# A new order for the start of the second layer: batch statistics, hidden tiles and weight splits on five engines

## The chip, the cores and the metric

The kernel runs on one core of a Trainium2 chip. The metric is the device time of one execution in microseconds. A core has TensorE (matrix products, written PE), VectorE (DVE), ScalarE (ACT), GpSimd (POOL) and SyncE (SP), which here only issues transfers. Each engine works through its own instructions in program order and waits on semaphores for the others. A result of TensorE lies in one of eight banks until another engine has taken it out.

## The reference

Two layers over x of 4 batches x 256 tokens x 256 features. Each layer adds an attention and a feed-forward part of the layer norm of x to x. Layer 0 has attention over 16 memory keys and two real ones, and a product with ternary weights. Layer 1 is what the change touches:

```
xn = layernorm(x)
q, k, v = xn @ w_qkv.T      # 32 query heads, 4 key heads, 64 wide
q, k = rope(q), rope(k)
x1 = softmax(causal(q @ k.T) / 8) @ v @ w_o.T
h  = gelu(ln(xn) @ ternary(w_fc).T * scale)      # 1024 wide
x2 = ln(h) @ ternary(w_proj).T * scale
out = x + x1 + x2
```

## The kernel before

**Arithmetic.** Products of layer 1 run on pairs of a high and a low part: ScalarE copies a value to the rounded type (`..._hi`), VectorE or GpSimd subtracts that from the full value (`..._lo`), and TensorE multiplies hi by hi, lo by hi and hi by lo. Attention weights are split the same way in 18 units (`weights_hi` on ScalarE, L460, `weights_lo` on GpSimd, L607), each into 128 x 512 elements; projections wait for the count of finished units (`w_lo`).

**From layer 0 to layer 1 (some 30 to 45 us).** For each batch b of 256 tokens TensorE computes `ffn_0(b)` (8 matmuls, L1070) and `attention_0(b)` (L1077) into one bank, VectorE adds that to x (`add0`, L819) and takes the statistics (`stats1`, L822), GpSimd takes the root (`batch_root`, L611), ScalarE or GpSimd normalises (`normal1`, `y1`), TensorE turns the tokens (`turn_tokens`), ScalarE copies out the high part (`tokens_hi`, L472), VectorE the low part (`tokens_lo`, L841; count `y1_lo`). `hidden_scale` (L833) is three tiny VectorE operations for a scale of two token tiles. `rounded` (L768) is the first half of making weights ternary, `sign` (L403) on ScalarE the second; `sum_up(2)` on TensorE gives the mean that `rounded(nat_proj)` needs.

**Steps 0 to 9 (some 40 to 95 us).** The feed-forward part of layer 1 goes over 8 tiles of 128 tokens. Tile t passes `fc(t)` on TensorE (L1126), `gelu(t)` on ScalarE (L496), `hidden_stats(t)` on VectorE (L863), `tile_root(t)` on GpSimd (L672), `hidden_T(t, half)` on TensorE, `hidden_hi` on ScalarE (L503), `hidden_lo` on VectorE (L881), `proj(t)` on TensorE (L1150) into bank 5 and `ffn_add(t)` on VectorE (L887), which frees bank 5. In step s TensorE does hidden_T(s-1), fc(s), turn_tokens(s+1) if there is one, proj(s-2), and a fill. A fill projects half of a group of query heads, or keys, or values of a batch (L1191, L1207); ScalarE copies it to `raw` (L489), SyncE turns halves of it by four transfers into `turned`, GpSimd applies rope in two products (L657, L659) and three sums (L667 to L669), SyncE places the result in qT or kT. Fills with rope are numbered as blocks: block 0 is the keys of batch 0, block 4 the second half of group 1's queries, filled in slot 0.

**Slots (some 90 us to the end).** 96 slots of scores, softmax and attention follow, one per unit of heads, with further fills between. The first two stand in steps 8 and 9 (`SLOTS_AT`): scores on TensorE, maxima on VectorE (L909), probabilities on ScalarE (L514). ScalarE copies a fill of a slot to `raw` behind that slot's probabilities.

The order on every engine is written out by hand. HI_IN says up to which unit ScalarE has split weights after each step.

## Time and profile before

| | |
|---|---|
| median of 3 runs | 387.27 us (385.73 to 387.32) |
| the profiled execution | 387.27 us, span 385.5 us |
| PE busy | 363.8 us (94%) |
| DVE busy | 306.7 us (80%) |
| POOL busy | 279.3 us (72%) |
| ACT busy | 249.9 us (65%) |
| TensorE's granted clock | 1.000 |

The span goes from the first instruction to the last. Busy time of PE is modelled, as matmuls are pipelined. Instructions are told by their line and by out<-in.

### The profile page before, as it was taken

The page shows a single profiled execution, that of the slowest core. Times are in us where ns is not written, and L with a number is a line of the kernel's source. Part 1 is how long each engine was busy: PE and PEld are TensorE (multiplying, and loading weights), DVE is VectorE, ACT ScalarE, POOL GpSimd, SP SyncE. Part 2 cuts the span into 40 slices and gives each one's busy share as a digit, 9 for nine tenths or more (in the row PEclk, how much of TensorE's full clock was granted, in tenths as well). Part 3 has the DMA queues.
Part 4 walks back from the last instruction along what each step waited for, and adds up shares of the span by engine and source line. Part 5 has one row for each costly group of instructions (what it writes and reads, how often), then busy time and mean ns, then how long its engine had stood idle before and what let it go on. Part 6 is the DMA issues. An engine that isn't in the chain of part 4 may idle for free.

```text
span 385.5 us, 8415 instructions
## 1 busy us (share of the span) xinstructions
PE 363.8 (94%) x2868; PEld 340.9 (88%) x2868; DVE 306.7 (80%) x683; ACT 249.9 (65%) x804; POOL 279.3 (72%) x238
## 2 busy tenths in 40 slices
PE   3999988998999998999999999999999999999995
PEld 1567878997899998999999999999999999998985
DVE  4959999866999887779777888787788879788882
ACT  1177874563987666667667676757666667767671
POOL 3417768789999997997779788666997777776000
PEclk9999999999999999999999999999999999999999
DMA  7996011613343246453344733333565443333300
GB/s 258 414 407 288 20 37 30 143 48 72 94 115 87 68 113 151 101 138 83 82 111 116 172 98 92 93 92 84 137 143 145 103 104 83 83 84 86 79 2 27
DMA packets 34219, 45.15 MB, mean 117 GB/s; under 512 B 5505, under 2 KB 25986, under 8 KB 33794
## 3 DMA queue, kind: packets, MB, share of 16 engines
q1 hardware_dynamic: 34032, 44.62, 43.2%
q8 instruction: 23, 0.38, 0.4%
q14 instruction: 18, 0.15, 0.1%
q10 hardware_dynamic: 146, 0.00, 0.0%
HBM read 13.14 MB, written 1.05 MB: 37 GB/s over the span
## 4 chain that ended last, share of the span: by engine, by line
PE 66%; POOL 15%; DVE 9%; SPq 3%; DMA 3%; ACT 2%; issue 2%; POOLq 0%
PE bank L1278 14%; PE bank L1241 11%; PE bank L1298 10%; PE bank L1002 10%; PE bank L1191 9%; PE bank L1244 3%; POOL woT_lo L605 3%; POOL rope_a L668 2%; POOL split_lo L669 2%; POOL split_hi L667 2%; POOL rope_b L659 2%; DMA wq0T<-in_L_attn_w_qkv_dram 2%; PE bank L1011 2%; PE bank L1150 2%; POOL rope_a L657 2%
## 5 line engine op out<-in xcount | busy, mean ns | idle before, releaser
L514 ACT ACTIVATE bank<-bank,neg_max 128x256 f32<-128x256 f32 (+1 forms) x256 | 101.3, 397 | 10.0 <-DVE neg_max L909 9.9
L523 ACT ACTIVATE probT_hi<-bank 128x512 fp32r<-128x512 f32 x96 | 57.6, 600 | 72.1 <-PE bank L1002 71.9
L909 DVE TENSOR_REDUCE neg_max<-bank 128x2 f32<-128x512 f32 (+1 forms) x96 | 65.9, 687 | 29.4 <-PE bank L1244 29.0
L1278 PE MATMUL bank<-probT_hi,v 128*128 128x256 f32 x384 | 76.4, 295 | 0.6 <-DVE oT_lo L937 0.6
L659 POOL TENSOR_TENSOR rope_b<-turned,cst 128x512 f32<-128x512 f32 x36 | 47.0, 1307 | 38.8 <-DMA turned<-raw 38.8
L1241 PE MATMUL bank<-kT,qT 128*128 128x256 f32 (+1 forms) x512 | 73.4, 276 | 1.4 <-DMA qT<-split_lo 1.4
L925 DVE TENSOR_TENSOR prob<-bank,rsum 128x512 f32<-128x512 f32 x96 | 66.4, 691 | 3.3
L1241 PEld LDWEIGHTS bank<-kT,qT 128*128 128x128 f32 x512 | 66.5, 191 | 1.6 <-DMA qT<-split_lo 1.6
L931 DVE TENSOR_TENSOR probT_lo<-bank,probT_hi 128x512 fp32r<-128x512 f32 x96 | 65.4, 681 | 0.5 <-ACT probT_hi L523 0.4
L1278 PEld LDWEIGHTS bank<-probT_hi,v 128*128 128x128 f32 x384 | 58.6, 189 | 3.5 <-issue 2.2
L1002 PE MATMUL bank<-cst,prob 128*128 128x128 f32 x384 | 57.9, 273 | 2.2 <-DVE prob L925 2.2
L1278 PE MATMUL bank<-probT_lo,v 128*128 128x256 f32 x192 | 54.1, 282 | 0.0
L514 ACT ACTIVATION_READ_ACCUMULATOR bank<-bank,neg_max 128x1 f32 x256 | 53.6, 210 | 0.0
L1002 PEld LDWEIGHTS bank<-cst,prob 128*128 128x128 f32 x384 | 45.7, 141 | 5.4 <-DVE prob L925 3.1
L669 POOL TENSOR_TENSOR split_lo<-rope_a,split_hi 128x512 fp32r<-128x512 f32 x36 | 46.3, 1285 | 2.8
L667 POOL TENSOR_TENSOR split_hi<-rope_a,rope_b 128x512 fp32r<-128x512 f32 x36 | 46.3, 1285 | 2.6
L668 POOL TENSOR_TENSOR rope_a<-rope_a,rope_b 128x512 f32<-128x512 f32 x36 | 47.0, 1305 | 0.0
L657 POOL TENSOR_TENSOR rope_a<-raw,cst 128x512 f32<-128x512 f32 x36 | 46.4, 1289 | 0.0
L937 DVE TENSOR_TENSOR oT_lo<-bank,oT_hi 128x256 fp32r<-128x256 f32 x64 | 27.2, 425 | 17.6 <-ACT oT_hi L528 17.3
L1278 PEld LDWEIGHTS bank<-probT_lo,v 128*128 128x128 f32 x192 | 36.3, 189 | 0.0
L1244 PE MATMUL bank<-mask_b,ident_b 128*128 128x256 bf16 (+1 forms) x96 | 30.6, 319 | 0.0
L1191 PE MATMUL bank<-xT_hi,qkvT_hi 128*128 128x256 f32 x144 | 30.2, 291 | 0.0
(155 smaller groups left out, 728.1 us busy)
## 6 DMA issues: line engine op xcount, KB each, us to landing
turned<-raw SPq DMA_DIRECT2D x144, 64.0 KB, 2.0
qT<-split_hi SPq DMA_DIRECT2D x64, 128.0 KB, 2.4
qT<-split_lo SPq DMA_DIRECT2D x64, 128.0 KB, 2.4
wq0T<-in_L_attn_w_qkv_dram SPq DMA_DIRECT2D x4, 512.0 KB, 8.2
wout<-in_L_attn_w_out_dram SPq DMA_DIRECT2D x4, 512.0 KB, 12.9
nat_qkv<-in_L_attn_w_qkv_dram SPq DMA_DIRECT2D x2, 1024.0 KB, 20.8
nat_o<-in_L_attn_w_o_dram SPq DMA_DIRECT2D x1, 2048.0 KB, 21.4
kT<-split_hi SPq DMA_DIRECT2D x16, 128.0 KB, 2.4
```

The source lines that it names most:

```text
L514: ins = nc.scalar.activation(own, own, ACT.Exp, bias=neg_max[it % 2][:, first + j:first + j + 1], accum_out=sums[it % 2][:, first + j:firs ...
L523: nc.scalar.activation(probT[0][:, n % 4, :], bank[2 + n % 2][:, :], ACT.Copy).then_inc(t_hi, 1)
L657: pool.tensor_tensor(a, whole, cos, ALU.mult)
L659: own_done(pool.tensor_tensor(z, half, sin, ALU.mult))
L668: own_done(pool.tensor_tensor(a, a, z, ALU.add))
L909: dve.tensor_reduce(neg_max[n // UNITS % 2][:, unit_columns(n % UNITS)], score_bank(n)[:, :].rearrange("p (h k) -> p h k", h=heads), AX.X, ...
L925: dve.tensor_tensor(a, e, share, ALU.mult).then_inc(s_norm, 1)
L931: dve.tensor_tensor(lo, bank[2 + n % 2][:, :], hi.bitcast(F32), ALU.subtract).then_inc(t_lo, 1)
L1002: ins = pe.transpose(ps[:, P * j:P * j + P], a, ident)
L1191: ins = pe.matmul(bank[place][:, SEQ * j:SEQ * j + SEQ], qkvT[w][:, k, at:at + P], xT[s][:, k, SEQ * b:SEQ * b + SEQ], start=i == 0, stop= ...
L1241: pe.matmul(ps[:, keys * j:keys * j + keys], qT[it % 2][:, h + j, P * c:P * c + P], kT[b % 2][:, g, s, 0:keys], start=j == 0 and s == 0, s ...
L1278: ins = pe.matmul(group_bank(), v[b % 2][:, DH * z:DH * z + P], p, start=m == 0, stop=m == last)
```

## The change

It changes the order of work on four engines from about 30 to 100 us, and one bank. On TensorE ffn_0(1) comes before attention_0(0), sum_up(2) before ffn_0(3), attention_0(3) before turn_tokens(0). Batch 1's turned tokens go to bank 4, not 5; the first hidden transpose, which uses bank 4, waits for y1_lo 2. On VectorE add0(2) and add0(3) come before hidden_scale(0) and tokens_lo(0); tokens_lo(1) and stats1(3) before rounded(nat_proj); hidden_stats(t) stands in step t+1 ahead of hidden_lo(t), and no longer in step t; hidden_factors and ffn_add come before tokens_lo. ScalarE takes over normal1(2) and normal1(3) from GpSimd, splits weight units earlier, and does sign(2) in step 1. GpSimd has another order of weights, roots and rope pieces.

```diff
@@ -227,7 +227,7 @@
             return []
 
         FILLS_IN = {0: [("k", 0)], 1: [("q", 0, 0)], 3: [("q", 0, 1)], 4: [("v", 0)], 6: [("q", 1, 0)]}
-        HI_IN = {1: 4, 2: 5, 3: 6, 4: 8, 5: 9, 6: 11, 7: 12}
+        HI_IN = {0: 5, 1: 6, 2: 7, 3: 8, 4: 9, 5: 10, 6: 11, 7: 12}
         HI_IN_SLOT = {4: 13, 5: 14, 6: 15, 7: 16, 8: 17, 9: 18}
         WCOL_STEP = 5
         SLOTS_AT = {8: (0,), 9: (1,)}
@@ -317,7 +317,7 @@
             return [w[:, 2 * j:2 * j + 2, :] for w in (nat_o, *woT)]
 
         def y1_bank(b):
-            return bank[(7, 5, 5, 6)[b]]
+            return bank[(7, 4, 5, 6)[b]]
 
         def out0_bank(b):
             return bank[(0, 1, 5, 6)[b]]
@@ -542,11 +542,10 @@
             act.wait_ge(ld["proj"], 16)
             nc.scalar.activation(abs_out[:, :], nat_proj[:, :, :].rearrange("p c n -> p (c n)"), ACT.Abs,
                                  accum_out=wsum[:, 2:3]).then_inc(proj_sum, 1)
+            weights_hi(1, 3)
             normal1(0)
-            weights_hi(1, 2)
             tokens_hi(0)
             normal1(1)
-            weights_hi(2, 3)
             done = 3
             for step in range(STEPS):
                 hidden_hi(step - 1, 0)
@@ -556,7 +555,9 @@
                 if step < B - 1:
                     tokens_hi(step + 1)
                 empty(FILLS_IN.get(step, ()))
-                if step == 0:
+                if step < B - 2:
+                    normal1(step + 2)
+                if step == 1:
                     sign(2, nat_proj[:, :, :], projT[:, :, :], tern_proj)
                 if step == TILES - 1:
                     nc.scalar.activation(table_use[:, 0:1], table_use[:, 1:2], ACT.Exp)
@@ -624,22 +625,11 @@
                 at = slice(SEQ * b, SEQ * b + SEQ)
                 pool.tensor_tensor(xT[1][:, :, at], yT_full[:, b, :].rearrange("p (k t) -> p k t", k=KC),
                                    xT[0][:, :, at].bitcast(F32), ALU.subtract).then_inc(lo0_done, 1)
-            def normal1(b):
-
-                pool.wait_ge(nb_done, b + 1)
-                for t in (2 * b, 2 * b + 1):
-                    ins = pool.tensor_scalar(y1[:, b, t % 2, :], x[:, b, t % 2, :], tok[:, 0, t:t + 1], tok[:, 3, t:t + 1],
-                                             ALU.mult, ALU.add)
-                ins.then_inc(y1_done, 1)
-
             weights_lo(0, 1)
             batch_root(0)
+            weights_lo(1, 3)
             batch_root(1)
-            weights_lo(1, 3)
             batch_root(2)
-            normal1(2)
-            batch_root(3)
-            normal1(3)
             made = [0]
 
             def own_done(ins):
@@ -672,29 +662,29 @@
             def tile_root(t):
                 root(ffac[:, t:t + 1, 1:2], t + B + 3)
 
+            weights_lo(3, 5)
+            batch_root(3)
             pool.wait_ge(ld["rope"], 16)
+            rope_products(0)
             tile_root(0)
-            weights_lo(3, 4)
+            rope_sums(0)
             tile_root(1)
-            rope_products(0)
+            weights_lo(5, 6)
+            rope_products(1)
             tile_root(2)
-            weights_lo(4, 5)
-            rope_sums(0)
+            rope_sums(1)
             tile_root(3)
-            rope_products(1)
-            weights_lo(5, 6)
-            tile_root(4)
-            rope_sums(1)
-            tile_root(5)
             weights_lo(6, 7)
             rope_products(2)
+            tile_root(4)
+            rope_sums(2)
+            tile_root(5)
+            weights_lo(7, 9)
             tile_root(6)
-            rope_sums(2)
-            weights_lo(7, 8)
+            rope_products(3)
             tile_root(7)
-            rope_products(3)
             rope_sums(3)
-            weights_lo(8, 10)
+            weights_lo(9, 10)
             for n in range(4, len(BLOCKS)):
                 rope_products(n)
                 rope_sums(n)
@@ -852,10 +842,10 @@
             stats1(0)
             add0(1)
             stats1(1)
+            add0(2)
+            add0(3)
             hidden_scale(0)
-            add0(2)
             tokens_lo(0)
-            add0(3)
             dve.wait_ge(sum_out, 3)
             weight_scale(2, bank[3][:, 0:1]).then_inc(scaled, 1)
             dve.wait_ge(scaled, 1)
@@ -968,24 +958,21 @@
                     empty(fills_at(n // UNITS, n % UNITS))
 
             stats1(2)
-            rounded(nat_proj[:, :, :], winv[:, 2:3])
             tokens_lo(1)
             stats1(3)
-            hidden_stats(0)
+            rounded(nat_proj[:, :, :], winv[:, 2:3])
             hidden_scale(1)
             for step in range(1, STEPS):
                 t = step - 1
                 if t < TILES:
+                    hidden_stats(t)
                     hidden_lo(t, 0)
                     hidden_lo(t, 1)
-                if step in (1, 2):
-                    tokens_lo(step + 1)
-                if step < TILES:
-                    hidden_stats(step)
                 if t >= 1:
                     hidden_factors(t - 1)
                     ffn_add(t - 1)
                 if step in (1, 2):
+                    tokens_lo(step + 1)
                     hidden_scale(step + 1)
                 empty(FILLS_IN.get(step, ()))
                 for n in SLOTS_AT.get(step, ()):
@@ -1082,9 +1069,7 @@
 
                 pe.wait_ge(y1_done, b + 1)
                 if b == 1:
-                    pe.wait_ge(o0_added, 3)
-                if b == 2:
-                    pe.wait_ge(y1_lo, 2)
+                    pe.wait_ge(p0_done, 1)
                 if b == 3:
                     emptied(pe, ("q", 0, 0))
                 transposes(y1_bank(b), [y1[:, b, e, P * k:P * k + P] for k in range(KC) for e in range(2)]).then_inc(y1_T, 1)
@@ -1095,18 +1080,18 @@
             ins.then_inc(p0_T, 1)
             m_products(3)
             ffn_0(0)
+            ffn_0(1)
             pe.wait_ge(p0_done, 1)
             pe.wait_ge(m_done, 1)
             pe.wait_ge(ld["bias"], 16)
             attention_0(0)
-            ffn_0(1)
             attention_0(1)
             ffn_0(2)
             attention_0(2)
+            sum_up(2, bank[3][:, 0:1])
             ffn_0(3)
+            attention_0(3)
             turn_tokens(0)
-            attention_0(3)
-            sum_up(2, bank[3][:, 0:1])
 
 
             def fc(t):
@@ -1133,8 +1118,8 @@
                 pe.wait_ge(f_gelu, t + 1)
                 if t:
                     pe.wait_ge(f_lo, 2 * t + half - 1)
-                elif half:
-                    pe.wait_ge(y1_lo, 1)
+                else:
+                    pe.wait_ge(y1_lo, 1 if half else 2)
                 transposes(hidden_bank(half), [ffn_h[t][:, P * k:P * k + P] for k in range(4 * half, 4 * half + 4)]).then_inc(f_T, 1)
 
             def proj(t):
```

## Rows read from the trace of the kernel before

**Rows 1.** Chain of waits, 31 to 66 us: start us, us, what.

```profile
30.78 1.15 PE bank L1070 x8
...
32.84 0.70 DVE x L819
...
35.70 1.02 POOL tok L591
...
39.55 0.76 DVE xT_lo L847 x2
...
54.14 1.21 DVE ffac L839
...
60.19 2.14 PE bank L1150 x16
```

**Rows 2.** Busy time by window: us, then PE, PEld, DVE, ACT, POOL.

```profile
50.00:60.00 10.00, 8.49 (x52) 7.00 (x52) 9.62 (x27) 6.14 (x13) 5.56 (x7) 1.00 0.12 29
```

**Rows 3.** TensorE's waits, whole span: us in total, times, longest us.

```profile
PE bank L1150 <- DVE x L887: 2.7, 2, 1.7
...
PE bank L1241 <- DMA qT<-split_lo: 1.4, 1, 1.4
```

**Rows 4.** Chain of waits, 86 to 160 us.

```profile
97.72 0.42 issue
98.14 1.30 POOL rope_b L659
...
139.54 1.31 POOL split_lo L669
...
149.56 0.65 SPq L377
...
154.00 1.11 PE bank L1241 x8
```

**Rows 5.** GpSimd's busy time in one window: window, us, busy.

```profile
98.14:140.84 42.70, 41.91 (x34) 1.00 0.39 92
```

**Rows 6.** Timeline of VectorE: start us, us, line, operation, [idle before <-releaser].

```profile
43.21 1.28 DVE L770 TENSOR_SCALAR nat_proj<-nat_proj,winv 128x2048 f32<-128x2048 f32 x1
...
60.15 0.62 DVE L838 TENSOR_TENSOR tok<-tok 128x2 f32<-128x2 f32 x1
60.80 1.22 DVE L839 SCALAR_TENSOR_TENSOR ffac<-tok,wscale 128x2 f32<-128x2 f32 x1
61.95 1.27 DVE L881 TENSOR_TENSOR hT_lo<-bank,hT_hi 128x512 fp32r<-128x512 f32 x2
...
85.65 0.69 DVE L866 BATCH_NORM_STATS2 fstat<-ffn_h 128x6 f32<-128x512 f32 x1 [0.60 <-ACT ffn_h L496]
...
88.51 1.28 DVE L881 TENSOR_TENSOR hT_lo<-bank,hT_hi 128x512 fp32r<-128x512 f32 x2
...
91.52 0.69 DVE L909 TENSOR_REDUCE neg_max<-bank 128x2 f32<-128x512 f32 x1
```

**Rows 7.** Timeline of ScalarE.

```profile
43.75 0.66 ACT L477 ACTIVATE xT_hi<-bank 128x256 fp32r<-128x256 f32 x2
...
93.16 0.60 ACT L489 ACTIVATE raw<-bank 128x512 f32<-128x512 f32 x1
```

**Rows 8.** Tile ffac, one operation: duration ns min/median/max, first and last start.

```profile
L839 DVE SCALAR_TENSOR_TENSOR ffac<-tok,wscale x4: 223/715/1222, 38.5 to 60.8; 128x2 f32<-128x2 f32 x4
```

**Rows 9.** Timeline of GpSimd.

```profile
43.38 1.98 POOL L591 TENSOR_TENSOR tok<-tok,neg_half 128x4 f32<-128x4 f32 x1 [0.84 <-DVE tok L716]
...
54.03 1.29 POOL L657 TENSOR_TENSOR rope_a<-raw,cst 128x512 f32<-128x512 f32 x1
```

**Rows 10.** Timeline of TensorE.

```profile
63.61 1.04 PE L1002 MATMUL bank<-cst,ffn_h 128*128 128x128 f32 x8
...
86.05 1.04 PE L1002 MATMUL bank<-cst,ffn_h 128*128 128x128 f32 x8
88.74 0.36 PE L1150 MATMUL bank<-projT,hT_hi 128*128 128x256 f32 x1 [1.65 <-DVE x L887]
```

## The prediction

> **What bounds the kernel now.** I read four views, in this order. The page shows TensorE busy for 94% of the span at full clock, so only its gaps can be won. The chain of waits from 31 to 66 us shows where the first gaps come from: it begins on TensorE with the layer-0 products and then runs almost wholly on VectorE until 60.19 us [rows 1]. From 50 to 60 us VectorE is busy for 9.62 of 10 us, TensorE for 8.49 [rows 2]. The totals of TensorE's waits show what there is to win after that: 2.7 us in two waits of proj for ffn_add, and one wait of 1.4 us for a transfer of qT [rows 3]. The chain from 86 to 160 us explains the last one. GpSimd works from the second rope product of block 4, at 98.14 us, to the last piece of block 8, 139.54 + 1.31 = 140.85 us, then SyncE issues transfers, and TensorE goes on at 154.00 us [rows 4]. In those 42.70 us GpSimd is busy 41.91 us [rows 5], so it has no slack: whatever moves 98.14 moves 154.00 by the same amount, and behind that TensorE is dense to the end. So the sum needs one number, the new time of that second product of block 4.
>
> **Its start time.** That product needs `turned`, hence SyncE's issues, hence the copy `raw` of block 4 on ScalarE at 93.16 us, which stands behind the first probabilities, which stand behind the first maxima on VectorE at 91.52 us [rows 6, 7]. The transfer had landed 0.42 us before GpSimd took it up [rows 4].
>
> **The change, part by part.**
>
> 1. ffn_0(1) now stands ahead of attention_0(0). Eight matmuls take 1.15 us in the chain at their first, cold place [rows 1]; warm I take 0.98. Add0(0), which started at 32.84 with VectorE waiting for it [rows 1], starts 0.98 later. Tile root, normal1(0), turn_tokens(0), all behind it, move along.
>
> 2. On VectorE add0(3) and hidden_scale(0) come ahead of tokens_lo(0). Against 39.55 us [rows 1] this adds one add0, 0.59 us, and takes away the 0.25 us that VectorE waited there: tokens_lo(0) and fc(0) come 0.98 + 0.59 - 0.25 = 1.3 us late, and 1.9 late with a hold of 0.6 (4 below). The rest of VectorE's queue is 0.7 late, 1.3 with the hold.
>
> 3. rounded(nat_proj), 1.2 us net, leaves its place ahead of tokens_lo(1). Before, it ended at 44.49, just when tokens_hi(1) on ScalarE did (43.75 + 0.66 = 44.41) [rows 6, 7], so it filled a wait. Now VectorE is ready at 43.21 + 1.3 = 44.5 and ScalarE, whose gelu(0) hangs on fc(0), at 44.41 + 1.9 = 46.3. VectorE stands idle for 1.8 us, with stats1(3), rounded and everything of the hidden tiles queued behind. TensorE too: the hidden transpose of tile 0 now waits for y1_lo 2, because batch 1 has moved to bank 4, and it starts near 47.2 us.
>
> 4. Small VectorE operations with both inputs in SBUF are held while GpSimd runs. hidden_scale(2) shows it: its last operation takes 1.21 us from 54.14 to 55.35, GpSimd's product 1.29 us from 54.03 to 55.32; the same operation takes 0.22 us at its shortest [rows 1, 8, 9]. For hidden_scale(3) the two operations took 0.62 and 1.22 us [rows 6]. Conversely a GpSimd root took 1.98 us beside rounded [rows 6, 9]; the same root without it takes 1.02 [rows 1]. All holds before come to about 2.8 us (1.0 + 0.45 + 1.0, and 0.35 in crumbs that I estimate from these). In the old order VectorE's tile statistics mostly found GpSimd waiting for their own root. The new order fills GpSimd from about 48.5 to 66 us: weights 3 and 4, a root, two products, a root, three sums, a root, weight 5, two products. Each full operation is 1.3 us. By laying them beside the new VectorE times I get these holds: stats1(1) 0.6 (weight 1 now runs before batch_root(1)), rounded 1.05, hidden_scale(1) 1.15, hidden_stats(0) 0.35, hidden_scale(2) 0.85 + 0.95, hidden_scale(3) 0.9. Sum 5.85, so 3.0 more than before. The bounds: 0 in all (2.8 less than before) if they all miss, and about 9 if each of some seven meets an operation at its start.
> The Trainium skill says it as a rule (SBUF — State Buffer, Who interferes with whom): a VectorE instruction with two SBUF inputs contends with a GpSimd instruction that reads SBUF, and whichever is second waits for the whole of the other. The 1.21 us row agrees. By the rule the small operations pay what I listed; by the 0.22 us row they would pay nothing, and the time would be that of the third rival.
>
> 5. The sum on VectorE up to the lower half of hidden tile 2, which frees tile 3's transposes: 61.95 [rows 6] + 0.98 - 0.25 + 1.8 + 3.0 = 67.5. Half a pair (0.64) and 0.14 to TensorE give 68.3 for hidden_T(3), which started at 63.61 [rows 10]: 4.7 us late. From there on both orders give VectorE about 4.1 us a step (2.86 from hidden_stats to the halves, and the pair 1.28 [rows 6]) against 4.6 to 6.1 of TensorE: no stall in either until step 8.
>
> 6. The gain. ffn_add(t-1) no longer stands behind hidden_stats of the tile after. At 88.74 us proj(6) had waited 1.65 us for it [rows 10]; this falls to about 0.05. The first such wait, 1.0 us before 60.19, goes too, but is inside the VectorE sum. So proj(6) is 4.7 - 1.6 = 3.1 us late.
>
> 7. But hidden_stats(7) now stands ahead of ffn_add(6) and so of the first maxima. hidden_T(7) starts at 86.05 [rows 10] + 4.7 = 90.75; ffn_add(5) is done some 0.6 later, 91.35; 4.1 us of VectorE work follow: maxima at 95.4, against 91.52: 3.9 late. The copy raw, SyncE's four issues and the landing go with it, and with the 0.4 us of slack the product of block 4 is 3.5 us late, at 101.6. GpSimd is ready by then: hidden_stats(7) asks for its root near 93, root and three sums end near 97.6, one weight and the first product near 100.1.
>
> **What costs nothing, and its cover.** ScalarE's weights 1 and 2 ahead of normal1(0) take about 1.1 us; they end near 37.5, before batch 0's root is done (35.70 + 0.98 + 1.02, and 0.3 for the product behind it: 38.0) [rows 1]; without item 1 they would cost 0.5. normal1(2) and (3) move from GpSimd to ScalarE (1.1 us each); sign(2) (2 us) moves to step 1, behind normal1(3). Both end before hidden_hi(1) matters, since that tile waits for VectorE. sum_up(2) waits about 0.6 us for ScalarE's sum with ffn_0(3) queued behind it; turn_tokens(0) waits longer for y1. On GpSimd one weight less stands between block 3 and block 4 (1.3 us); it waits for the transfer then anyway. SyncE's order is the same; block 0's eight issues come earlier, and block 2's turn behind them is not needed before GpSimd gets to it.
>
> **The sum.** 154.00 becomes 157.5. The profiled execution took 387.27 us with a span of 385.5, and is itself the median: 387.27 + 3.5 = 390.8 us.
>
> **Rivals.**
> - *TensorE sets 154 us, not GpSimd.* If GpSimd catches up between 101 and 144 us, the old wait of 1.4 us [rows 3] takes up part of TensorE's 3.1: 387.27 + 3.1 - 1.4 = 389.0. Against it: 41.91 busy of 42.70 us.
> - *Holds no more than before.* Then 61.95 + 2.5 = 64.5, hidden_T(3) is 1.7 late, and the same steps (less 1.2) give +0.5: 387.8. For it: the places are chance; against it: a GpSimd that is filled while VectorE runs.
> - *Not slower: no hold at all*, because GpSimd's operations end up in VectorE's idle 1.8 us and behind roots. VectorE would be ready at 61.6, hidden_T(3) is then set by TensorE at about +0.4, and the freed wait of proj(6) wins: 0.4 - 1.2 = -0.8, 386.5. It decides once holds fall below about 1 us in all; every further microsecond that TensorE finds in its early gaps comes on top, down to some 384.8.
> - *Holds near their upper bound*, 9 us: +3.1 more, 393.9.
>
> **How the numbers follow.** Chances: forecast 0.50, TensorE sets it 0.10, equal holds 0.17, no hold 0.13, upper bound 0.10. A measurement can tell about 0.5% (1.9 us) from no change. Slower: 0.50 + 0.10 and, as 389.0 lies just below the line of 389.2, half of the first rival and a little of the second, 0.67. Faster: the better part of the fourth case, 0.09. Same: 0.24. Range 386.6 to 393.0: it leaves out the best of the no-hold case and the worst of the last.
>
> **What would show it.** Right: add0(0) near 33.8; VectorE idle for 1.8 us before tokens_lo(1); TensorE stalled some 4 us before the transposes of hidden tile 1; hidden_scale operations of 0.6 to 1.3 us; no wait at proj(6); first maxima near 95.4; block 4's second product near 101.6 and the wait for qT ending near 157.5. Wrong: hidden_T(3) before 65 us, the first maxima before 93 us, or a GpSimd that stands idle after 102 us.

## The result, and the profile after

The change made the kernel slower: 393.85 us (median of 4 runs, 391.77 to 395.7) against 387.29 us for the kernel before on the same chip. The ratio is 1.0166, with a 95% interval of 1.0132 to 1.0201, so +6.4 us by ratio and +6.56 us by the medians. The forecast was 390.8 us with a range of 386.6 to 393.0. Its sign was right; its size was 3 us short, and the time lies above the range.

**A zero for comparing executions.** Layer 0's first transposes stand behind 24 products. Their start scatters by up to 3 us between executions, whatever the kernel. Timelines of TensorE, before, then after, then e1_busy (an experiment below that is the same as after up to here):

```profile
10.60 6.93 PE L1011 MATMUL bank<-wq0T,blk_k 128*64 128x256 f32 x24 [1.48 <-DMA wq0T<-in_L_attn_w_qkv_dram]
17.46 1.09 PE L1002 MATMUL bank<-cst,y 128*128 128x128 f32 x8
```

```profile
10.68 5.39 PE L998 MATMUL bank<-wq0T,blk_k 128*64 128x256 f32 x24 [1.79 <-DMA wq0T<-in_L_attn_w_qkv_dram]
16.00 1.09 PE L989 MATMUL bank<-cst,y 128*128 128x128 f32 x8
```

```profile
10.66 8.36 PE L998 MATMUL bank<-wq0T,blk_k 128*64 128x256 f32 x24 [1.64 <-DMA wq0T<-in_L_attn_w_qkv_dram]
```

The weights had landed at nearly the same time. What differs is the pace of the products: they start 0.22 us apart throughout in after, while before begins with 0.43 us and e1_busy stays at 0.43 us for longer. The change has no part in that.

The profiled execution of after started the transposes 1.46 us early and has a span of 390.0 us against 385.5. From this row to the end it is 374.0 against 368.0, so +6.0 us, close to the +6.56 of the medians. Below, "from zero" means counted from this row.

The page of after. Its last line is TensorE's granted clock in tenths, 9.75 us a digit:

```profile
span 390.0 us, 8415 instructions
...
PE 365.6 (94%) x2868; PEld 343.1 (88%) x2868; DVE 311.1 (80%) x683; ACT 251.7 (65%) x808; POOL 276.9 (71%) x234
...
PEclk9999689999999999999999999999999999999999
```

The digits 6 and 8 have no counterpart on the page of before, where all forty are 9. The windows of after (columns: busy us of PE, PEld, DVE, ACT, POOL with counts, then granted clock, DMA share, GB/s) narrow them down:

```profile
36.00:40.00 4.00, 2.02 (x13) 1.32 (x11) 3.83 (x11) 1.79 (x5) 3.55 (x5) 0.93 0.02 8
40.00:45.20 5.20, 3.63 (x9) 2.78 (x10) 3.47 (x18) 1.09 (x2) 1.54 (x4) 0.50 0.00 0
45.20:50.00 4.80, 4.38 (x30) 4.06 (x29) 2.63 (x12) 4.09 (x9) 0.10 (x1) 0.89 0.06 15
...
54.00:58.00 4.00, 1.31 (x7) 1.34 (x8) 3.83 (x11) 3.38 (x4) 3.84 (x6) 0.81 0.27 66
58.00:60.00 2.00, 2.00 (x7) 1.71 (x7) 1.97 (x2) 1.20 (x3) 2.00 (x2) 0.53 0.03 8
...
102.67:145.37 42.70, 41.23 (x344) 39.76 (x343) 38.33 (x74) 33.20 (x117) 41.91 (x33) 1.00 0.40 94
```

From 40 to 45.2 us TensorE was granted 0.50 of its clock, which is 1.2 instead of 2.4 GHz, and again nearly so from 58 to 60. The waits of TensorE (us in total, times, longest) tell what it did before, beside [rows 3]:

```profile
PE bank L989 <- DVE hT_lo L871: 3.8, 1, 3.8
PE bank L1111 <- DVE xT_lo L837: 3.4, 1, 3.4
...
PE bank L1226 <- DMA qT<-split_lo: 1.4, 1, 1.4
```

The two waits of proj for ffn_add (2.7 us) are gone, as forecast, and two longer ones are there: 3.4 us ahead of fc(0) and 3.8 us ahead of the transposes of hidden tile 1. The clock fell in each. The work right behind them pays, as the chain of waits of after shows (start, duration):

```profile
41.57 3.76 PE bank L1111 x8
...
56.69 1.94 PE bank L989 x8
58.63 2.49 PE bank L1111 x8
...
144.04 1.31 POOL split_lo L659
...
158.57 1.11 PE bank L1226 x8
```

fc(0) took 3.76 us. In before it took 2.1 us, from 40.45 to 42.16 + 0.39 by TensorE's timeline:

```profile
40.45 0.48 PE L1126 MATMUL bank<-fcT,xT_hi 128*128 128x512 f32 x1 [0.65 <-DVE xT_lo L847]
...
42.16 0.39 PE L1126 MATMUL bank<-fcT,xT_lo 128*128 128x512 f32 x1
```

VectorE's timeline of after holds the other half of the story (start, duration, operation, in brackets the idle time before it):

```profile
36.65 0.91 DVE L817 TENSOR_SCALAR tok<-mv 128x2 f32<-128x2 f32 x1
...
37.80 0.98 DVE L819 TENSOR_TENSOR tok<-tok,mv 128x2 f32<-128x2 f32 x1
...
47.20 0.76 DVE L837 TENSOR_TENSOR xT_lo<-bank,xT_hi 128x256 fp32r<-128x256 f32 x2 [3.38 <-ACT xT_hi L477]
...
51.07 1.05 DVE L828 TENSOR_TENSOR tok<-tok 128x2 f32<-128x2 f32 x1
52.16 1.21 DVE L829 SCALAR_TENSOR_TENSOR ffac<-tok,wscale 128x2 f32<-128x2 f32 x1
...
55.10 0.72 DVE L862 TENSOR_TENSOR ffac<-ffac,fmv 128x1 f32<-128x1 f32 x1
...
57.91 1.02 DVE L828 TENSOR_TENSOR tok<-tok 128x2 f32<-128x2 f32 x1
58.96 1.20 DVE L829 SCALAR_TENSOR_TENSOR ffac<-tok,wscale 128x2 f32<-128x2 f32 x1
...
64.98 1.21 DVE L828 TENSOR_TENSOR tok<-tok 128x2 f32<-128x2 f32 x1
...
68.37 1.29 DVE L871 TENSOR_TENSOR hT_lo<-bank,hT_hi 128x512 fp32r<-128x512 f32 x2
...
96.46 0.68 DVE L899 TENSOR_REDUCE neg_max<-bank 128x2 f32<-128x512 f32 x1
```

Operations that take 0.16 to 0.22 us when nothing is in the way took 0.7 to 1.2 us in eight places. Each of the eight ended within 0.05 us of the end of a GpSimd operation that had started before it, as the last one, which ended at 66.19 with GpSimd's product at 66.17 (first line below). The idle time before tokens_lo(1) is 3.38 us; the forecast had 1.8. GpSimd then carries the loss to the end. Its timeline in after:

```profile
64.87 1.30 POOL L649 TENSOR_TENSOR rope_b<-turned,cst 128x512 f32<-128x512 f32 x1
...
102.67 1.28 POOL L649 TENSOR_TENSOR rope_b<-turned,cst 128x512 f32<-128x512 f32 x1 [1.50 <-DMA turned<-raw]
```

The second product of block 4 starts at 102.67, and in the 42.70 us behind it GpSimd is busy for 41.91 us (last line of the windows above), to the digit as before [rows 5].

Where the loss stands along the way (us from zero, after less before; "forecast" is the prediction's own figure):

| stage | before | after | difference | forecast |
|---|---|---|---|---|
| add0(0) | 15.38 | 16.33 | +0.95 | +0.98 |
| fc(0) | 22.99 | 25.57 | +2.6 | +1.9 |
| tokens_lo(1) | 26.98 | 31.20 | +4.2 | +1.9 |
| hidden_lo(0, 0) | 32.40 | 39.85 | +7.45 | none stated |
| transposes of hidden tile 3 | 46.15 | 53.39 | +7.2 | +4.7 |
| first maxima | 74.06 | 80.46 | +6.4 | +3.9 |
| second product, block 4 | 80.68 | 86.67 | +6.0 | +3.5 |
| last piece, block 8 | 122.08 | 128.04 | +6.0 | +3.5 |
| end of span | 368.0 | 374.0 | +6.0 | +3.5 |

The loss is forecast 2.4 us too small at tokens_lo(1), and 2.5 us from hidden tile 3 to the end. So all that is missing arose before tokens_lo(1), which started at 47.20 us in after and at 44.44 in before:

```profile
44.44 0.76 DVE L847 TENSOR_TENSOR xT_lo<-bank,xT_hi 128x256 fp32r<-128x256 f32 x2
```

From there to the low parts of hidden tile 2, VectorE took 68.37 - 47.20 = 21.17 us; the forecast has 67.5 - 46.3 = 21.2. From hidden tile 3 on, 1.2 us are won back in forecast and trace alike.

### The profile page after: what moved, and what is told of

Read it like the earlier page. It is cut to its first block, busy times and chain, and to the rows that moved or that the text cites. A ratio compares the mean times of both kernels' runs of the same rounds, so it can differ in the third digit from the quotient of the medians.

```text
span 390.0 us, 8415 instructions
## 1 busy us (share of the span) xinstructions
PE 365.6 (94%) x2868; PEld 343.1 (88%) x2868; DVE 311.1 (80%) x683; ACT 251.7 (65%) x808; POOL 276.9 (71%) x234
## 3 DMA queue, kind: packets, MB, share of 16 engines
HBM read 13.14 MB, written 1.05 MB: 36 GB/s over the span
## 4 chain that ended last, share of the span: by engine, by line
PE 71%; POOL 12%; DVE 7%; SPq 3%; DMA 3%; ACT 2%; issue 2%; POOLq 0%
PE bank L1263 14%; PE bank L1226 11%; PE bank L989 11%; PE bank L1283 10%; PE bank L1176 10%; PE bank L1111 4%; PE bank L1135 3%; PE bank L1229 3%; POOL woT_lo L606 2%; POOL rope_a L658 2%; DMA wq0T<-in_L_attn_w_qkv_dram 2%; POOL split_lo L659 2%; POOL split_hi L657 2%; POOL rope_b L649 2%; POOL rope_a L647 2%
## 5 line engine op out<-in xcount | busy, mean ns | idle before, releaser
L659 POOL TENSOR_TENSOR split_lo<-rope_a,split_hi 128x512 fp32r<-128x512 f32 x36 | 46.3, 1286 | 2.8
L657 POOL TENSOR_TENSOR split_hi<-rope_a,rope_b 128x512 fp32r<-128x512 f32 x36 | 46.3, 1286 | 2.5
```

## The experiments

All measurements in one table; the stage columns are us from zero, the wait is TensorE's for qT, and the ratio is to the kernel before run beside it.

| run | fc(0) | hidden_lo(0, 0) | block 4 | block 8 | end | qT wait | median, us | ratio [95%] |
|---|---|---|---|---|---|---|---|---|
| before | 22.99 | 32.40 | 80.68 | 122.08 | 368.0 | 1.4 | 387.29 | 1 |
| after | 25.57 | 39.85 | 86.67 | 128.04 | 374.0 | 1.4 | 393.85 | 1.0166 [1.0132, 1.0201] |
| e1_busy | 25.58 | 37.84 | 84.64 | 126.03 | 372.2 | 1.5 | 390.84 | 1.0104 [1.0068, 1.014] |
| e2_ffn1_back | 24.94 | 39.23 | 86.26 | 127.64 | 375.1 | 1.4 | 395.11 | 1.0197 [1.0159, 1.0235] |
| e3_ffn1_ahead | 23.79 | 34.34 | 82.62 | 123.98 | 369.8 | 1.2 | 389.73 | 1.007 [1.0041, 1.0099] |
| e4_one_input | 25.96 | 40.73 | 88.85 | 130.27 | 378.1 | 1.8 | 396.24 | 1.0226 [1.018, 1.0273] |
| e5_busy_scale | 25.59 | 38.29 | 83.80 | 125.18 | 371.5 | 1.7 | 391.12 | 1.0079 [1.0059, 1.0099] |
| e6_scale_before | 22.98 | 32.39 | 80.16 | 121.54 | 367.4 | 1.2 | 387.10 | 0.9984 [0.9956, 1.0011] |
| e7_add_first | 22.98 | 32.39 | 79.12 | 120.25 | 366.4 | 2.7 | 386.95 | 0.9988 [0.9958, 1.0017] |
| e8_busy_rounded | 25.59 | 36.94 | 83.78 | 125.17 | 373.1 | 1.8 | 390.59 | 1.0063 [1.0044, 1.0082] |
| e9_late_weights | 22.99 | 32.39 | 80.60 | 119.48 | 366.2 | none | 385.05 | 0.9922 [0.9895, 0.9949] |
| e10_combined | 22.98 | 33.57 | 80.33 | 118.93 | 365.1 | 0.2 | 383.47 | 0.987 [0.9843, 0.9897] |
| e11_ffn1_clock | 23.78 | 33.19 | 81.46 | 122.84 | 369.1 | 1.7 | 388.2 | 0.9977 [0.995, 1.0003] |
| e12_busy_ffn1_back | 24.92 | 37.16 | 83.97 | 125.37 | 371.7 | 1.7 | 391.02 | 1.0059 [1.0027, 1.0091] |
| e13_busy_first | 25.59 | 37.88 | 85.99 | 127.38 | 372.7 | 0.7 | 393.54 | 1.0137 [1.0073, 1.0202] |
| e14_busy_second | 25.58 | 39.87 | 86.71 | 128.10 | 375.8 | 1.5 | 393.88 | 1.0155 [1.0088, 1.0222] |
| e15_changed_again | 25.59 | 39.88 | 86.79 | 128.20 | 374.2 | 1.3 | 393.3 | 1.0146 [1.0075, 1.0217] |
| e16_combined_clock | 22.99 | 32.41 | 79.20 | 117.83 | 363.9 | none | 381.62 | 0.9844 [0.9794, 0.9894] |

Apart from after (profiled again as e15), each kernel was profiled once, and fixed work repeats within 0.1 us from zero (see the columns of before, e6, e7 and e9 up to hidden_lo(0, 0)). So the stages tell apart what the medians can't. But a fall of TensorE's clock is part of the one execution that was profiled, and moves every stage behind it.

**The clock: e1_busy.** The changed kernel with matmuls of no use laid into the two long waits. They write banks that are overwritten later, so only TensorE's activity differs.

```diff
+            def keep_busy(b, n):
+                for _ in range(n):
+                    pe.matmul(bank[b][:, :], ident_b[:, :], mask_b[:, :, :].rearrange("p j q -> p (j q)"), start=True, stop=True)
+
+            keep_busy(2, 14)
             for step in range(STEPS):
                 t = step - 1
+                if step == 2:
+                    keep_busy(0, 16)
```

> The changed kernel with matmuls added whose result nobody reads: 14 of 512 columns ahead of fc(0) and 16 ahead of the transposes of hidden tile 1, in TensorE's waits. In the changed kernel the granted clock is 0.50 from 40 to 45.2 us and 0.53 from 58 to 60, behind TensorE waits of 3.42 and 3.79 us. Theory 'clock': fc(0) takes 3.76 us in the chain there against 1.95, and the transposes and fc(2) about 1.3 more than before; both are on the path, so with the clock kept up the kernel becomes some 3 us faster than the changed one, about 390.5 (ratio to the kernel before near 1.008), clock 1.00. Rival 'VectorE alone': hidden tile 1 waits for VectorE anyway, the clock costs nothing: 393 to 394, same as the changed kernel.

The windows of e1_busy show the clock at 1.00 where after had 0.74 and 0.87, and its chain of waits shows fc(0) at 2.13 us:

```profile
39.00:52.00 13.00, 11.48 (x65) 8.38 (x65) 10.56 (x38) 8.10 (x17) 6.33 (x10) 1.00 0.07 16
52.00:65.00 13.00, 12.12 (x78) 9.12 (x78) 12.55 (x30) 9.82 (x18) 12.42 (x13) 1.00 0.19 44
```

```profile
44.54 2.13 PE bank L1111 x8
```

VectorE's timeline of the same run:

```profile
48.54 0.75 DVE L837 TENSOR_TENSOR xT_lo<-bank,xT_hi 128x256 fp32r<-128x256 f32 x2 [1.75 <-ACT xT_hi L477]
...
50.87 1.18 DVE L820 TENSOR_SCALAR tok<-mv 128x2 f32<-128x2 f32 x1
...
52.03 2.31 DVE L760 TENSOR_SCALAR nat_proj<-nat_proj,winv 128x2048 f32<-128x2048 f32 x1
```

The idle time before tokens_lo(1) is 1.75 us: the forecast's 1.8. Hidden tile 3 is 5.1 us late (forecast 4.7), the second product of block 4 4.0 late (3.5), the end 4.2 late, and the time +4.0 us by ratio. So the clock is worth 1.8 to 2.0 us by the profiles (374.0 and 374.2 less 372.2), and 1.6 to 2.4 us by the ratios of e15 and after less that of e1. The intervals of these ratios overlap a little, so the size rests on the profiles. The rest of the change costs about 4 us, and the forecast had 3.5.

**The first stretch alone, the second alone, and the change again: e13_busy_first, e14_busy_second, e15_changed_again.** Edits: only `keep_busy(2, 14)`; only `keep_busy(0, 16)`; neither.

> The changed kernel with the 14 unused matmuls ahead of fc(0) only. Theory: fc(0) takes 1.95 us instead of 3.76, VectorE's wait before tokens_lo(1) is 1.75 us instead of 3.4, and hidden tile 1 starts 1.7 us sooner; behind TensorE's wait of 3.8 us the clock falls as before, and the 1.3 us there stay. Counted from the first transposes of layer 0 the first maxima come at 79.0 to 79.9 (changed kernel 80.46, e1 78.43). Rival 'the whole cost lies in the second stretch': 80.4.

> The changed kernel with the 16 unused matmuls ahead of the transposes of hidden tile 1 only. Theory: fc(0) stays at 3.8 us; the transposes and fc(2) take 2.9 instead of 4.3 us, the first maxima come at 79.0 to 79.9. Rival 'VectorE sets the pace there anyway': 80.4.

> The changed kernel itself, beside the others on one chip: ratio 1.0166 as before if the clock falls in most executions; the difference to e1_busy (1.0104) is then the cost of the clock in medians, 2.4 us, and the profiled 1.8 us is the low side of it.

The chain of waits of e13_busy_first:

```profile
41.91 2.14 PE bank L1111 x8
...
55.04 1.94 PE bank L989 x8
56.98 3.41 PE bank L1111 x8
```

With the first stretch held up, hidden_lo(0, 0) came 2.0 us earlier (37.88 against 39.88), but at block 4 only 0.8 us were left. The clock fell in the second wait instead, of 3.4 us, and stayed down longer than after that wait in the changed kernel: fc(2) took 3.41 us against 2.49 in after and 2.80 in e15. With the second stretch alone held up nothing came back (86.71 against 86.79); hidden_lo(0, 0) was as late as in after (39.87), and fc(0) took 3.77 us in its chain. The two stalls don't add: only both together gave the 2.15 us (84.64 against 86.79). The first maxima came at 79.78 in e13, as expected, and at 80.5 in e14, as its rival had it. e15 repeats after to 0.2 us in each stage, and all 25 executions of the changed kernel have a mean granted clock of 0.982 to 0.987, while those of the kernel before have 0.991 to 1.000. So the fall of the clock belongs to the order and not to one execution.

**ffn_0(1): e2_ffn1_back, e3_ffn1_ahead, e11_ffn1_clock, e12_busy_ffn1_back.** The move undone in after, done alone in before, done alone with two stretches of matmuls of no use behind it (`keep_busy(2, 7)` ahead of turn_tokens(0), `keep_busy(2, 3)` ahead of fc(0)), and undone in e1's kernel. The move as e3 makes it:

```diff
             ffn_0(0)
+            ffn_0(1)
             pe.wait_ge(p0_done, 1)
...
             attention_0(0)
-            ffn_0(1)
             attention_0(1)
```

> The changed kernel with ffn_0(1) behind attention_0(0) again. Theory: VectorE's chain starts with add0(0), which waited 1.27 us; this gives about 1 us back, 392.5. It does not shorten TensorE's wait before fc(0), so the clock stays low and the rest of the loss stays. Rival 'the early order is the cause of most of it': 390 or less.

> The kernel before with ffn_0(1) ahead of attention_0(0) and nothing else. Theory: VectorE's chain is on the path until 60 us, so all of it is 1 us later: 388.3, less the 0.4 us of slack before block 4's second product: 387.9 to 388.3 (ratio 1.0015 to 1.003). Rival 'VectorE's start is covered': 387.3, ratio 1.000.

> e3_ffn1_ahead with 7 unused matmuls ahead of turn_tokens(0) and 3 ahead of fc(0). In e3 fc(0) took 3.14 us against 1.95 in the kernel before, and the first maxima came 1.9 us late. Theory 'half of that is the order, half the clock': with the clock at 1.00 the maxima come 0.9 to 1.1 us late and block 4's second product 0.6 to 1.0; ratio 1.002 to 1.003. Rival 'all of it is the order': as e3, 1.007.

> e1_busy with ffn_0(1) behind attention_0(0) again. In e2 the same step back gained 0.95 us at add0(0), and nothing was left of it at the first maxima while the clock was low. Theory: with the clock kept up it stays: the first maxima come 0.9 us earlier than in e1_busy, counted from the first transposes, and the time is 389.9. Rival 'TensorE's order does not matter behind the waits of VectorE': as e1_busy, 390.8.

add0(0) moved by 0.95 us in all four, as forecast. At block 4 the move alone cost 1.94 us in before (e3), yet 0.78 with the clock kept (e11), and undoing it returned 0.67 of the loss in e1's kernel (e12). The windows of e3_ffn1_ahead show a clock of 0.66 behind the move:

```profile
41.00:46.00 5.00, 4.35 (x16) 3.54 (x16) 4.49 (x16) 2.35 (x5) 3.66 (x3) 0.66 0.00 0
```

Its fc(0) took 3.36 us in the chain. That this fall comes from the move isn't shown: in e10 (below) the clock fell at the same place, with nothing changed ahead of it, and 29 of 60 executions of the kernel before have a mean clock of 0.991 to 0.996 as well. All eight of e3 are below 1.000, but of its 1.94 us only the 0.78 of e11 can be put down to the order. e3's time lies above what was expected for it. In after, undoing the move alone (e2) returned 0.4 us at block 4, because the clock falls anyway; its end is no better (395.11 us, where 392.5 was expected), since the clock fell a third time near 160 us (last section). The medians put e11 at no measurable difference (0.9977, interval to 1.0003), so the 0.78 us rests on its profile alone. The median of e12 is not told from that of e1 either.

**The holds: e4_one_input, e5_busy_scale, e6_scale_before.** The small two-input operations rewritten as single-column operations with the second input as scalar operand: in e4 all of stats1, hidden_scale and hidden_stats of the changed kernel, in e5 those of hidden_scale(1) to (3) and hidden_stats on top of e1, in e6 those of hidden_scale(2) and (3) and hidden_stats in the kernel before. The part in hidden_scale:

```diff
-                link(dve.tensor_tensor(f1[:, own], f1[:, own], ms[:, own], ALU.mult))
-                dve.scalar_tensor_tensor(ffac[:, own, 0], c[:, own], wscale[:, 1:2], f1[:, own], ALU.mult, ALU.mult).then_inc(f_fac, 1)
+                for t in (2 * b, 2 * b + 1):
+                    ins = dve.tensor_scalar(f1[:, t:t + 1], f1[:, t:t + 1], ms[:, t:t + 1], None, ALU.mult)
+                link(ins)
+                for t in (2 * b, 2 * b + 1):
+                    ins = dve.tensor_scalar(ffac[:, t, 0:1], c[:, t:t + 1], wscale[:, 1:2], f1[:, t:t + 1], ALU.mult, ALU.mult)
+                ins.then_inc(f_fac, 1)
```

> The changed kernel; the small VectorE operations with two inputs in SBUF (in stats1, hidden_scale and hidden_stats) are replaced by operations on one column with the second factor as a scalar operand, two for one in the first two. Theory 'holds': they are not held by GpSimd any more. Holds in the changed kernel came to about 6 us, of which some 4.5 lie between 51 and 66 us on VectorE's path; against it stand some 1.5 us for added instructions. The first maxima come 2 to 3 us earlier and the time falls to 390.5 to 391.5; if TensorE's waits get shorter the clock may also gain. Rival 'holds are not on the path' or 'a scalar operand is held as well': 393 to 394.

> The changed kernel with the unused matmuls of e1_busy, and hidden_scale(1) to (3) and the last operation of hidden_stats on single columns with a scalar operand. With the clock kept up, only VectorE's holds differ from e1_busy. There L828 (1.01, 1.21) and L829 (1.21) of hidden_scale(2) and (3) were held, 2.9 us in all; the single columns add 0.37 us per hidden_scale. Theory 'holds on the path': VectorE reaches the lower half of hidden tile 2 some 1.8 us sooner, the first maxima come 1.5 to 1.8 us earlier and the time is some 1.5 us below e1_busy (389.3). Rival 'another hold takes their place': within 0.5 us of e1_busy.

> The kernel before with hidden_scale(2) and (3) on single columns and the last operation of hidden_stats with a scalar operand. The holds there were 1.0 + 0.45 + 1.0 us of VectorE's path, against 0.7 us added. Theory 'holds are on the path in the kernel before as well': hidden tile 3 starts 1 to 1.5 us sooner and the kernel gains about 1 us (386.2, ratio 0.997). Rival: TensorE's waits only move to proj(6) and the qT transfer: ratio 1.000.

e4 missed: it was to be faster than after and took 396.24 us. The intervals of the two overlap, but in the profile block 4 came 2.2 us later. VectorE's timeline of e4_one_input:

```profile
39.26 1.24 DVE L706 TENSOR_SCALAR tok<-tok 128x2 f32<-128x2 f32 x1
...
41.80 0.34 DVE L833 TENSOR_SCALAR tok<-tok 128x1 f32<-128x1 f32 x2
42.17 0.46 DVE L836 TENSOR_SCALAR ffac<-tok,wscale 128x1 f32<-128x1 f32 x2
...
52.91 2.39 DVE L760 TENSOR_SCALAR nat_proj<-nat_proj,winv 128x2048 f32<-128x2048 f32 x1
```

The rewritten operations were not held (0.34 and 0.46 us for two each). But the hold moved to the next operation that GpSimd could catch: a tensor_scalar on two columns, 1.24 us instead of 0.16, and rounded, 2.39 instead of 1.28. fc(0) came 0.4 us later than in after, TensorE's waits grew from 3.4 and 3.8 to 3.6 and 4.3 us, and the clock stayed low for longer. (A third fall near 164 us, of the kind told in the last section, came on top.) The Trainium skill (SBUF — State Buffer, Who interferes with whom) lists tensor_scalar among the operations that can take the port pair shared with GpSimd when their operands allow it. The rows fit it: the two-column form was held, the single-column form was not.

With the clock kept, and only hidden_scale and hidden_stats rewritten, block 4 came 0.84 us earlier (e5 against e1), and in the kernel before 0.52 (e6). These are the holds of hidden_scale net of what moved elsewhere; the forecast had laid 3.85 us on hidden_scale(1) to (3) and 0.35 on hidden_stats. In the medians neither is told from its counterpart, and e5's is at its rival's value: it gained less than the 1.5 to 1.8 us expected.

**The order of VectorE's steps: e7_add_first, e8_busy_rounded.** e7 puts hidden_stats(t) behind ffn_add(t-1) in the kernel before, with GpSimd's roots moved to match. e8 puts rounded back ahead of tokens_lo(1) in e1's kernel.

```diff
+                    if t:
+                        hidden_stats(t)
                     hidden_lo(t, 0)
                     hidden_lo(t, 1)
-                if step in (1, 2):
+                if step == 1:
                     tokens_lo(step + 1)
-                if step < TILES:
-                    hidden_stats(step)
...
+                if step == 2:
+                    tokens_lo(step + 1)
```

```diff
             stats1(2)
+            rounded(nat_proj[:, :, :], winv[:, 2:3])
             tokens_lo(1)
             stats1(3)
-            rounded(nat_proj[:, :, :], winv[:, 2:3])
```

> The kernel before with one part of the change: hidden_stats(t) in step t+1 and ffn_add ahead of it, and the roots 6 and 7 placed behind the sums of block 2 and the products of block 3 on GpSimd. Theory: both TensorE waits for ffn_add (1.0 and 1.65 us) go. The first maxima come behind hidden_stats(7), so that they gain only 0.5 to 1 us, and GpSimd, busy from 82 us on, gains nothing: the wait for qT grows from 1.4 to some 3 us, time 386.8 to 387.3 (ratio 0.999 to 1.000). Rival 'TensorE sets the end': 385.0 (0.994).

> The changed kernel with the unused matmuls of e1_busy and rounded(nat_proj) back between stats1(2) and tokens_lo(1). In e1_busy VectorE stands idle for 1.75 us before tokens_lo(1), and rounded takes 2.31 us later, 1.0 of it a hold. Theory 'idle time filled': the first maxima come 2 to 2.3 us earlier and the time is some 2 us below e1_busy, 388.8. Rival: what follows rounded is held by GpSimd in its place and half of it is lost: 389.8.

This part of the change is a gain when done alone: block 4 is 1.56 us and the end 1.6 us earlier, and proj's waits for ffn_add are gone. TensorE arrives early and waits for GpSimd's chain, as its waits in e7_add_first show:

```profile
PE bank L1243 <- DMA qT<-split_lo: 2.7, 1, 2.7
```

The median gained less than it can tell (0.9988, interval 0.9958 to 1.0017). In e8, hidden_lo(0, 0) came 0.9 us earlier than in e1 and so did block 4, less than half of what was expected; VectorE's idle time before tokens_lo(1) fell to 0.54 us. rounded itself was not held there (1.28 us against 2.31), but the next two-input operation was (1.06 us against 0.16), and e8's own matmuls of no use, which ended at 54.66, kept the transposes of tile 1 back by 0.8 us.

**GpSimd's chain: e9_late_weights.** In the kernel before, the last two pieces of the lower weight halves, which aren't needed for long, move from behind block 7 to behind blocks 9 and 10, and so out of the chain from block 4 to block 8.

```diff
-                weights_lo(2 * n + 2, min(2 * n + 4, len(W_UNITS)))
+                weights_lo(*{4: (10, 12), 5: (12, 14), 6: (14, 16), 9: (16, 17), 10: (17, 18)}.get(n, (0, 0)))
```

> The kernel before with GpSimd's last two weight pieces moved from behind block 7 to behind blocks 9 and 10; nothing else. Theory 'GpSimd's chain sets TensorE's time at 154 us': block 8 is ready 2.5 us sooner, the 1.4 us wait for qT goes, and the kernel gains 1.2 to 1.4 us (385.9, ratio 0.9965). Rival 'TensorE and its first slots set it': ratio 1.000.

Block 8 was done 2.6 us earlier, the wait for qT is gone, and the end came 1.8 us earlier; 385.05 us, ratio 0.9922. The gain is larger than expected: by ratio the interval is 2.0 to 4.1 us, and the expectation's ratio was 0.9965. It shows that the chain read from [rows 4] and [rows 5] does set TensorE: moving only its far end moved the end of the kernel.

**Together: e10_combined, e16_combined_clock.** The kernel before with e9, e7 and e6; e16 also has short stretches of matmuls of no use (3 ahead of turn_tokens(0), 2 ahead of fc(0), 6 ahead of the transposes of hidden tile 1).

> The kernel before with three things: ffn_add ahead of hidden_stats (as e7_add_first), hidden_scale(2) and (3) on single columns (as e6_scale_before), and GpSimd's last two weight pieces later (as e9_late_weights). e7 left TensorE a wait of 2.7 us for qT. Theory: this wait goes with the weights; counted from the first transposes of layer 0 the span is 366.4 us in e7 and would be 363.5 to 364; time 383.5 to 384.5, ratio 0.990 to 0.993. Rival 'the qT transfer is set by SyncE's issues, not by GpSimd': the wait stays, ratio 0.997.

> e10_combined with 3, 2 and 6 unused matmuls in its three early waits. In e10 the granted clock was 0.87 from 39 to 52 us and block 0's copy came at 28.6 us, 1.6 us late. Theory: the clock stays at 1.00 there, and the span counted from the first transposes is 363.5 to 364.5 (e10 365.1), ratio 0.985. Rival 'the later waits take it up': 365, ratio 0.987.

e10: 383.47 us, ratio 0.987. Its clock was 0.87 from 39 to 52 us, and hidden_lo(0, 0) was 1.2 us late by it. e16 repaired that. Its page and TensorE's waits:

```profile
span 380.0 us, 8423 instructions
...
PE 362.8 (95%) x2861; PEld 341.2 (90%) x2879; DVE 305.5 (80%) x687; ACT 250.1 (66%) x804; POOL 279.3 (74%) x238
...
PEclk9999999999999999999999999999999999999999
```

```profile
PE bank L1012 <- DVE hT_lo L889: 0.4, 1, 0.4
PE bank L1142 <- DVE xT_lo L855: 0.2, 1, 0.2
```

381.62 us, ratio 0.9844 (0.9794 to 0.9894): faster than before and than after. No wait for qT or ffn_add is left, and TensorE's waits ahead of the early hidden tiles are 0.6 us in all.

## Why the prediction was wrong

**The step that failed is 3, by a term that it put at nothing: TensorE's clock.** It has ScalarE ready for tokens_lo(1) at 44.41 + 1.9, that is, it moves the start of fc(0) and keeps its duration. "What bounds the kernel now" read the full clock off the page of before, and no step asked whether the new waits would keep it. Yet the prediction listed "TensorE stalled some 4 us before the transposes of hidden tile 1" as a sign of being right: the wait was forecast, what it does to the clock was not. The wait ahead of fc(0) is the other one. In before, attention_0(3) and sum_up(2) filled 1.1 us of that stretch on TensorE (38.66 to 39.80 us); they now stand ahead of turn_tokens(0), and VectorE puts one more add0 and two holds in front of tokens_lo(0). In the profile of before, TensorE's longest wait in that region was 1.7 us and the clock stayed at 1.00. At half clock fc(0) took 3.76 us, where it takes 2.1 with the clock kept (before, e1), so 1.65 us more. With the 0.7 us that step 2 was short (below), this is the 2.4 us that the forecast lacks at tokens_lo(1) and, within 0.2 us, all that it lacks at the end. The Trainium skill (TensorE: Matmul & The Clock Gate, Part 1, What's actually happening) says that the clock is gated by how busy TensorE has been recently; by the two waits and the 0.50 behind them the trace agrees. Cost at the end: 1.8 to 2.0 us in the profiles. It decides the outcome: e1, without it, took 1.0104 of the kernel before, which is 391.3 us on the forecast's base and inside the range.

By the steps:

1. *ffn_0(1) ahead, +0.98 at add0(0).* Measured +0.95, and alone +0.95 in e3 and e11. Right in size. What it does further on was hidden in the sum: 0.7 to 0.8 us at block 4 with the clock kept (e11, e12).
2. *fc(0) +1.9 with one hold.* Measured +2.6. Two holds met stats1(1), at 36.65 and 37.80, not the one of 0.6. Both are in the timeline above; 0.7 us too little.
3. *VectorE idle for 1.8 us before tokens_lo(1).* Measured 3.38; with the clock kept 1.75 (e1). The step was right given fc(0)'s duration, and that was the failed assumption: the half clock behind the wait adds the other 1.63 us. The price of rounded's move came out as some 0.9 us (e8), of the 1.2 to 1.3 that it could be.
4. *Holds of 5.85 us, 3.0 more than before.* The eight held rows of after sum to 8.30 us, and their free durations (0.17, 0.16, 0.16, 0.22, 0.16, 0.16, 0.22, 0.16) to 1.41, so 6.9 us of holds. The total was some 1.0 us short, and all of that lies in stats1(1), ahead of fc(0), which it made 0.7 us later (step 2). Behind tokens_lo(1) the sum was right, 5.3 us for 5.25, but in part by luck: rounded was not held (1.05 forecast), and hidden_scale(1) was held 1.9 instead of 1.15, hidden_stats(0) 0.55 instead of 0.35, hidden_scale(3) 1.05 instead of 0.9. In e1 the two-column L820 and rounded were held instead. That a two-column tensor_scalar could be held (L817, L820) was not in the list.
5. *Tile 3's transposes +4.7.* Measured +7.2; with the clock kept +5.1. The terms from tokens_lo(1) on were right in sum; the start that they were added to was 2.4 us too early.
6. *The waits of proj for ffn_add go.* Right; e7 shows that this part alone gives 1.6 us. Here it is inside the balance: TensorE was later than that.
7. *First maxima +3.9, block 4 +3.5, TensorE's wait at 157.5.* Measured from zero +6.4, +6.0, and 158.57 on the clock of an execution that had started 1.46 us earlier. The steps from tile 3 on (0.8 us won up to the maxima, 0.4 behind them) came out to the tenth.

**The rivals.** TensorE sets the end (389.0): no, GpSimd's 42.70 us were just as full and the wait for qT stayed at 1.4. Equal holds and no holds: no, 6.9 us were held against some 2.8 before. Holds near the upper bound (393.9) gave the measured time nearly to the digit, by luck: the rows hold 6.9 us, not 9, and the clock made up the rest. A reader who had only the time would have picked the wrong cause.

**What stays open.** With the clock kept 4.0 to 4.2 us remain. Each undone alone, ffn_0(1) returned 0.7, hidden_scale's form 0.85 and rounded 0.9 us (block 8 of e12, e5 and e8 against e1); at the end of the span e12 is 0.5 and e5 0.7 us ahead of e1, and e8 none, as its clock fell once more. All three together were not run, so whether they add, and how the last 1.7 us, from which the 1.6 us gained by the order of ffn_add (e7) are already taken off, divide between the holds in stats1 and the place of hidden_stats(7), is not settled. Nor was the change's GpSimd order tried alone.

## What to carry to other kernels

A forecast of a reordering needs one more question than "which wait ends last": how long does TensorE now stand idle at a stretch, and what is the first work behind it? Here two waits of 3.4 and 3.8 us, where the kernel before had 1.7, added about 2 us that no duration row of before could show; some matmuls of no use in them gave it back, but only when both were filled. Small VectorE operations that meet GpSimd need the same care: in e4 the rewritten ones were no longer held, but the next in the queue were, and in e5 and e6 only 0.8 and 0.5 us were left of a larger expected gain. So cost the queue and not the instruction.

## What the runs showed of the hardware

TensorE's clock after a wait doesn't follow from the wait's length alone. In e14_busy_second it fell a further time where TensorE waited 1.5 us for qT; windows of that run:

```profile
156.00:169.00 13.00, 11.42 (x82) 10.73 (x81) 7.75 (x16) 6.99 (x29) 11.06 (x9) 0.87 0.53 126
```

It did so in e2 (1.4 us), e4 (1.8) and e8 (1.8) as well, but not in before (1.4), after (1.4), e1 (1.5), e5 (1.7) or even e7 (2.7). It cost 1.2 to 2.0 us each time: from block 8 to the end those four took 247.5 to 247.9 us, these five 245.9 to 246.3. Ahead of fc(0), e10 waited 0.76 and then 0.65 us, to 0.01 us as before, e6, e7 and e9 did; its clock fell there, to 0.52 from 40.5 to 44 us, and theirs did not. One profile without a fall is no proof that an order is free of it.

The same 128x2 operation takes 0.16 us alone and up to 1.3 us beside GpSimd, also in the form with one input (L706 1.24, L820 1.18 and 1.31), while two single-column operations took 0.34 us together.

The first transposes of layer 0 started anywhere from 16.00 to 18.96 us. The last wait for weights ahead of them ended between 10.5 and 11.1 us in all 18 profiles, so the landing of the weights explains 0.6 us at most; the 24 products between took 5.39 to 8.36 us. In e3 the granted clock was 0.50 from 11.5 to 14.9 us, and its transposes started at 17.94. A comparison of spans from single profiles carries up to 3 us of that unless it is counted from this row.
